# Layer norms of a two-layer transformer kernel: mean, rstd and the sum of squares read from PSUM, the low parts on GpSimd, and three preparations placed in the feed-forward

## What was changed

- Mean and rstd are no longer copied to SBUF: the mean is spread to another PSUM tile, and VectorE subtracts it and multiplies by rstd with PSUM as an operand. GpSimd's subtraction of the mean is gone. The sum of squares is accumulated in PSUM (the last add writes SBUF).
- GpSimd makes the low parts; VectorE no longer does.
- In the third norm GpSimd also subtracts the masked part, and ScalarE takes all four token sums of a pair, VectorE only the four maxima; VectorE forms the features of the next pair before the maxima of this one.
- Band matrix, mask load and the split of the third feed-forward weight block are placed in the feed-forward; weight blocks are split one block earlier.

```diff
 
 
-        third, region_d = weights_and_norm("_3", region_c)
+        (edge, band), at = row(region_c, ("edge", [P, 2 * EDGE + P], F32), ("band", [P, 2, 3, P], F32))
+        third, region_d = weights_and_norm("_3", region_c + 2 * NT * 4)
...
             sp.dma_start(up32[0:NR, :], a["up"]).then_inc(up_loaded, 16)
             for r in (NR, NR + 32):
                 sp.dma_start(up32[r:r + 1, :], a["b"]).then_inc(up_loaded, 16)
-            with sp.Fori(1, J // 2) as i:
+            sp.dma_start(edge[:, :], a["edge"]).then_inc(edge_loaded, 16)
+            for m in (2, 3):
+                stream(a["w"], N_F, J, m, m % 2)
+            sp.wait_ge(lowlo_ready, 1)
+            sp.wait_ge(up_lo, 2)
+            sp.dma_start(mask[:, :, :], m_dram.rearrange("p j b t -> p j (b t)")).then_inc(mask_loaded, 16)
+            with sp.Fori(2, J // 2) as i:
                 for par in range(2):
                     stream(a["w"], N_F, J, 2 * i + par, par)
...
+                            (st_done, 1), (olo_done, 1), (map_done, 4), (avg_done, 4), (sf_ready, 2), (gated, 2)):
                 pool.sem_inc(free, n)
 
             def add_sum(u, j, acc_s):
                 pool.wait_ge(sum_done, J * u + j)
                 nc.gpsimd.tensor_tensor(acc_s[:, :], acc_s[:, :], blk(x, j), ALU.add).then_inc(sum_done, 1)
 
-            def centre(u, mean, xc):
-
-                pool.wait_ge(mean_ready, u + 1)
-                for j in range(2):
-                    if u > 0:
-                        pool.wait_ge(yt_ready, J * u)
-                    centre_block(u, j, j, mean, xc)
-                with pool.Fori(1, J // 2) as i:
+            def low_parts(n0, yt):
+
+                with pool.Fori(0, J // 2) as i:
                     for par in range(2):
-                        pool.wait_ge(yt_ready, J * u + 2 * i + par - 1)
-                        centre_block(u, 2 * i + par, par, mean, xc)
-
-            def centre_block(u, j, par, mean, xc):
-                nc.gpsimd.tensor_tensor(xc[:, par, :], blk(x, j),
-                                        mean[:, :], ALU.subtract).then_inc(xc_ready, 1)
-
-
-            acc_s, acc_q, mean, rstd, sq, xc, yt = ln[1]
+                        m = 2 * i + par
+                        pool.wait_ge(yhi_ready, n0 + m + 1)
+                        pool.sem_inc(pool_passed, 1)
+                        nc.gpsimd.tensor_tensor(blk(y[:, 1], m), yt[:, par, :], blk(y[:, 0], m),
+                                                ALU.subtract).then_inc(ylo_ready, 1)
...
                     add_sum(u, m, acc_s)
 
             sums(1, ACC3B)
-            centre(1, mean, xc)
+            low_parts(J, yt)
             sums(2, ACC4 + 1)
 
-            pool.wait_ge(mean_ready, 3)
             pool.wait_ge(mask_loaded, 16)
             with pool.Fori(0, J // 2) as i:
                 for par in range(2):
-                    pool.wait_ge(yt_ready, 2 * J + 2 * i + par - 1)
-                    centre_block(2, 2 * i + par, par, mean, xc)
-                for par in range(2):
                     pool.wait_ge(yt_ready, 2 * J + 2 * i + par + 1)
-                    pool.wait_ge(map_done, 2 * i + par + 1)
-                    pool.wait_ge(avg_done, 2 * i + par + 1)
+                    pool.wait_ge(sf_ready, 2 * i + par + 1)
+                    pool.wait_ge(map_done, 4 * i + par + 1)
+                    pool.wait_ge(avg_done, 4 * i + par + 1)
+                    pool.sem_inc(pool_passed, 1)
                     nc.gpsimd.tensor_tensor(yt[:, par, :], blk(mask, 2 * i + par),
                                             blk(yf, 2 * i + par), ALU.mult).then_inc(cf_ready, 1)
+                for par in range(2):
+                    pool.wait_ge(cf_ready, 2 * i + par + 1)
+                    pool.wait_ge(map_done, 4 * i + par + 3)
+                    pool.wait_ge(avg_done, 4 * i + par + 3)
+                    pool.sem_inc(pool_passed, 1)
+                    nc.gpsimd.tensor_tensor(sq[:, par, :], blk(yf, 2 * i + par), yt[:, par, :],
+                                            ALU.subtract).then_inc(sf_ready, 1)
             pool.wait_ge(zeroed, 8)
             with pool.Fori(0, J) as m:
                 pool.wait_ge(x3_ready, m + 1)
                 add_sum(3, m, acc_s)
-            centre(3, mean, xc)
+            low_parts(2 * J, yt)
 
...
-            def std(u, rstd):
+            def std(u):
                 act.wait_ge(var_ready, u + 1)
                 nc.scalar.activation(tok[0:NQ, 3, :], tok[0:NQ, 2, :], ACT.Sqrt, bias=eps[0:NQ, 0:1]).then_inc(std_ready, 1)
-                act.wait_ge(rstd_spread, u + 1)
-                nc.scalar.activation(two(rstd[:, :]), acc[:, 2:4, 0:NH_TOK], ACT.Copy).then_inc(rstd_ready, 1)
...
                     split_o(2 * i + 1 + par, 1 - par)
                     squares(1, ACC3B, 2 * i + par, par)
             def split_f(k, par):
-                split_w(N_F + k, par, 3, ACC4 + k if not isinstance(k, int) or k > 1 else 0)
...
                 .then_inc(up_hi, 1)
             split_y(1, J, yt)
             split_f(1, 1)
...
 
-            with act.Fori(0, J // 2 - 1) as i:
+            with act.Fori(0, J // 2 - 2) as i:
                 for par in range(2):
                     squares(2, ACC4 + 1, 2 * i + par, par)
-                    split_f(2 * i + 2 + par, par)
-            for m in (J - 2, J - 1):
+                    split_f(2 * i + 3 + par, 1 - par)
+            for m in range(J - 4, J):
                 squares(2, ACC4 + 1, m, m % 2)
-            std(2, rstd)
+                if m == J - 4:
+                    split_f(J - 1, 1)
+            std(2)
...
                 split_w(N_L + n, n, 3, ACC5)
-            def channel_sum(kind, par, m, place):
+            def channel_sum(kind, par, m):
 
                 part = (yt, sq)[kind]
                 for b in range(NB):
-                    bank = place[:, b // 4, b % 4 * NQ:(b % 4 + 1) * NQ]
+                    h = b // 4
+                    place = (acc[:, h, :], (stp, pvo)[h][:, :], spill[:, 0, h, :], spill[:, 1, h, :])[2 * kind + par]
+                    bank = place[:, b % 4 * NQ:(b % 4 + 1) * NQ]
                     ins = nc.scalar.activation(bank, part[:, par, b * NQ:(b + 1) * NQ], ACT.Copy,
                                                accum_out=maps[:, 1, kind, bass.ds(m + 1, 1), b:b + 1].rearrange("p o b -> p (o b)"))
                 return ins
 
             act.wait_ge(map_zero, 1)
             with act.Fori(0, J // 2) as i:
-                act.wait_ge(avg_done, 2 * i + 2)
-                act.wait_ge(cf_ready, 2 * i + 1)
-                channel_sum(0, 0, 2 * i, acc[:, 0:2, :])
-                act.wait_ge(sf_ready, 2 * i + 1)
-                channel_sum(1, 0, 2 * i, acc[:, 2:4, :]).then_inc(avg_done, 1)
-                act.wait_ge(cf_ready, 2 * i + 2)
-                channel_sum(0, 1, 2 * i + 1, sco[:, :, :]).then_inc(avg_done, 1)
+                for kind, ready in enumerate((cf_ready, sf_ready)):
+                    for par in range(2):
+                        act.wait_ge(avg_done, 4 * i + 2 * kind + par + 1)
...
-            def spread_tokens(n, bank):
+                spread_tokens(4, acc, 2).then_inc(rstd_spread, 1)
+
+            def spread_tokens(n, place, bank):
 
                 for b in range(NB):
                     at = b % 4 * NQ
-                    mm = nc.tensor.matmul(acc[:, bank + b // 4, at:at + NQ], tok[0:NQ, n, b:b + 1].to_broadcast([NQ, P]),
+                    mm = nc.tensor.matmul(place[:, bank + b // 4, at:at + NQ], tok[0:NQ, n, b:b + 1].to_broadcast([NQ, P]),
                                           ident32[0:NQ, 0:NQ], start=True, stop=True)
                 return mm
...
 
             def ff_main(m, par):
                 pe.wait_ge(w_lo, N_F + m + 1)
-                product(2 - 2 * par, w16[3][:, par], y, J, more=True)
+                product(2 - 2 * par, w16[3][:, par], y, J, more=True).then_inc(main_done, 1)
 
...
         def _(dve):
-            def zero(acc_s, acc_q):
-                for t in (acc_s, acc_q):
-                    nc.vector.memset(t[:, :], 0.0).then_inc(zeroed, 1)
+            square_sum = sco[:, :, 0:NH_TOK]
+
+            def zero(acc_s):
+                nc.vector.memset(acc_s[:, :], 0.0).then_inc(zeroed, 1)
+                nc.vector.memset(square_sum, 0.0).then_inc(zeroed, 1)
 
             def add_squares(u, j, par, acc_q, sq):
+
                 dve.wait_ge(zeroed, 2 * u + 2)
                 dve.wait_ge(sq_ready, J * u + j + 1)
                 if not (isinstance(j, int) and u == 0 and j == 0):
                     dve.wait_ge(sqsum_done, J * u + j)
-                nc.vector.tensor_tensor(acc_q[:, :], acc_q[:, :], sq[:, par, :], ALU.add).then_inc(sqsum_done, 1)
-
-            def moments(u, mean):
+                last = isinstance(j, int) and j == J - 1
+                nc.vector.tensor_tensor(two(acc_q[:, :]) if last else square_sum, square_sum, two(sq[:, par, :]),
+                                        ALU.add).then_inc(sqsum_done, 1)
```

(213 more changed lines are left out.)

11 lines of the change are left out of this document (2 added, 9 removed).

## The program it belongs to

```python
def _layernorm(x, axis=-1, eps=1e-05):
    m = jnp.mean(x, axis=axis, keepdims=True)
    v = jnp.var(x, axis=axis, keepdims=True)
    return (x - m) / jnp.sqrt(v + eps)

# x (8, 100, 2048), context (8, 722, 2048), all float32
x = x + attention(_layernorm(x), context, Wq, Wk, Wv, Wo)      # 16 heads, 4 KV heads
x = x + ffn(_layernorm(x), W, b, A, B, gate_w, gate_b)         # x @ W.T + b + gated low rank
f = _layernorm(x)                                              # third norm: channel features
mask = top-k mask over the channels of the context
c, s = mask * f, (1 - mask) * f
A1, A2 = (sigmoid(relu(batch_norm(conv1d([max over tokens, mean over tokens of the part]))))
          for part in (c, s))
x = x + c * A1 + s * A2
x = x + mixture(_layernorm(x), A, B, Wr, br)                   # 8 heads of rank 16, routed
```

## Where the time went without the edit

| what | value |
|---|---|
| time, median of 3 runs | 2501.06 us (2500.76 to 2504.83) |
| the profiled execution: time / span | 2496.37 us / 2493.2 us |
| busy: TensorE, VectorE, ScalarE, GpSimd | 83%, 72%, 28%, 30% of the span |
| 0 to 50 us, first sums: a GpSimd add (L604) and a VectorE add (L1385) of a block | 2.4 us and 2.46 us |
| first norm, first to last block (L1408 to L1412) | 64.2 to 119.8 us |
| second norm, the same | 1804.5 to 1859.9 us |
| TensorE in the feed-forward, one block of 128 outputs | 17.26 us |
| third norm's spreads begin / band matrix / eight pairs / maps done | 2165.2 / 2170.5 to 2180.7 / 2180.6 / 2269.9 us |
| gating, a pair of blocks, with the squares for the fourth norm | 9.43 us |
| fourth norm, first to last block | 2380.6 to 2436.0 us |
| granted TensorE clock, 60 to 125 / 1780 to 1900 / 2180 to 2240 / 2380 to 2430 us | 0.68 / 0.71 / 0.50 / 0.57 |

### Profiler output for the unedited kernel

How to read it: one execution, slowest core, us unless ns; L and a number is a source line. 1 busy time by engine, 2 the same in 40 slices (tenths; PEclk the granted TensorE clock), 3 DMA queues, 4 the chain that set the end, 5 groups by cost and what they waited for, 6 DMA issues and landing times.

```text
span 2493.2 us, 33594 instructions
## 1 busy us (share of the span) xinstructions
PE 2057.1 (83%) x11770; PEld 1195.9 (48%) x11770; DVE 1793.5 (72%) x4322; ACT 710.4 (28%) x1451; POOL 752.6 (30%) x566
## 2 busy tenths in 40 slices
PE   1599889999999999999999998979668999700057
PEld 1255445555555555555555564545424555500033
DVE  7887677887978879788797886946682222387984
ACT  2211312323233232322323222323320111155620
POOL 6500021424233242432424221223250110184460
PEclk9699989999999999999999999989768999855558
DMA  5053454324233342323423125533300111200002
GB/s 223 0 225 131 164 158 126 90 60 145 65 106 93 75 135 71 110 86 69 134 68 110 54 62 194 187 111 114 106 17 34 68 50 50 90 0 0 2 0 106
DMA packets 137153, 229.85 MB, mean 92 GB/s; under 512 B 69250, under 2 KB 89986, under 8 KB 132226
## 3 DMA queue, kind: packets, MB, share of 16 engines
q1 hardware_dynamic: 132420, 220.04, 28.4%
q0 software_dynamic: 4608, 8.20, 1.3%
HBM read 191.89 MB, written 26.21 MB: 87 GB/s over the span
## 4 chain that ended last, share of the span: by engine, by line
PE 69%; DVE 19%; issue 5%; ACT 3%; DMA 2%; POOL 1%; DVEq 1%; ACTq 0%; SPq 0%; POOLq 0%
PE acc L1043 17%; PE acc L1084 15%; PE acc L1097 10%; PE acc L1198 7%; PE acc L1109 5%; PE stp L1156 4%; PE pvo L1171 4%; DVE over L1481 4%; DVE y L1412 3%; DVE acc_q L1385 3%; PE sco L1136 2%; DVE yt L1408 1%; PE acc L1031 1%; PE pvo L1017 1%; ACT y L748 1%
## 5 line engine op out<-in xcount | busy, mean ns | idle before, releaser
L1043 PE MATMUL acc<-y,w 128*128 128x400 f16 x2784 | 507.6, 345 | 60.3 <-DVE y L1412 55.8
L1481 DVE TENSOR_SCALAR_CACHE_REDUCE over<-t,best 128x622 f16<-128x622 f32 x640 | 522.0, 854 | 0.9
L1084 PE MATMUL acc<-c,wkv 128*128 128x411 f16 x2304 | 429.2, 339 | 20.4 <-DMA c<-latent_split 20.4
L640 POOL TENSOR_TENSOR p<-p,p 128x400 f16<-128x400 f32 (+1 forms) x224 | 217.3, 970 | 668.4 <-ACT p L843 667.9
L1043 PEld LDWEIGHTS acc<-y,w 128*128 128x128 f16 x2784 | 276.5, 100 | 289.0 <-DVE y L1412 63.1
L1097 PE MATMUL acc<-wkv,c 128*128 128x384 f16 (+1 forms) x1920 | 340.4, 329 | 0.0
L1084 PEld LDWEIGHTS acc<-c,wkv 128*128 128x128 f16 x2304 | 223.0, 98 | 199.3 <-issue 28.0
L841 ACT ACTIVATE p<-stp 128x400 f32<-128x400 f32 (+1 forms) x224 | 112.5, 502 | 643.6 <-PE stp L1156 640.7
L604 POOL TENSOR_TENSOR acc_s<-acc_s,x 128x800 f32<-128x800 f32 x64 | 136.9, 2140 | 421.9 <-DVE x L1733 272.9
L1097 PEld LDWEIGHTS acc<-wkv,c 128*128 128x128 f16 (+1 forms) x1920 | 187.1, 100 | 127.8 <-issue 14.0
L619 POOL TENSOR_TENSOR xc<-x,mean 128x800 f32<-128x800 f32 x64 | 158.1, 2490 | 106.8 <-DVE yt L1408 58.0
(11 more groups left out here) (196 smaller groups left out, 2828.5 us busy)
## 6 DMA issues: line engine op xcount, KB each, us to landing
t<-ctx SPq DMA_DIRECT2D x64, 722.0 KB, 4.4
c<-ctx SPq DMA_DIRECT2D x128, 361.0 KB, 3.8
w_a<-wo SPq DMA_DIRECT2D x32, 768.0 KB, 4.4
w<-w SPq DMA_DIRECT2D x16, 1024.0 KB, 4.8
w<-wq SPq DMA_DIRECT2D x12, 1024.0 KB, 6.6
x<-x SPq DMA_DIRECT2D x5, 1600.0 KB, 10.9
latent_split<-y SPq DMA_DIRECT2D x2, 3200.0 KB, 14.3
c<-latent_split SPq DMA_DIRECT2D x16, 400.0 KB, 6.8
```

What stands on the lines that cost most here:

```text
L640: nc.gpsimd.tensor_tensor(p16[0:w, k % 4, 1, :], p32[0:w, k % 2, :], p16[0:w, k % 4, 0, :], ALU.subtract).then_inc(plo_done, 1)
L1043: mm = nc.tensor.matmul(acc[0:rows, bank + h, 0:NH_TOK], wb[:, l, j, :], rhs[:, r, j, half(h)], start=(j == 0 and l == 0 and r == 0), stop ...
L1084: mm = nc.tensor.matmul(acc[:, K_BANK[m] + h, 0:SH], wkv[:, l, j, m * P:(m + 1) * P], c16[:, r, j, half(h, SH)], start=(j == 0 and l == 0 ...
L1481: nc.vector.tensor_scalar(over[:, side, :], t32[:, 2 * (q % TR) + side, NQ:NC], lst[:, side, probe:probe + 1], None, ALU.is_gt, ALU.add, a ...
```

## A guess before measuring

TensorE was taken to limit attention and the feed-forward, the cadence of a pair of blocks the norms. Savings of 55 + 5 + 10 + 7 + 25 + 11 = 113 us gave 2388 us, 2372 to 2410 in 8 of 10 cases.

## Measured

Run time went down by 5.2%.

The changed kernel takes 2372.31 us (median of 4 runs, 2370.55 to 2374.5), the kernel before 2502.94 us (4 runs, 2500.76 to 2504.96): 130.6 us less, a ratio of 0.9479 with a 95% interval of 0.9462 to 0.9495.

What follows compares the result with a forecast made beforehand.

Steps and rivals of the forecast that it cites:

- the mechanism of the forecast: Norms: a VectorE operation with its other operand in PSUM keeps its time inside a GpSimd run, as 0.97 us with one SBUF input.
- A pair of blocks in the norms: Norms: cadence of 7.46 us in the second norm falls to about 4.5; three norms from 55 to about 37 us each, 55 us saved.
- The third norm's pair: Third norm: cadence of 11.25 us becomes ScalarE's 32 sums of 0.27, near 8.9; 18 us in eight pairs, less 2 at the tail.
- Gating: Gating: 9.43 us becomes ScalarE's 7.8 us, 11 us saved.
- The first sums: First sums: GpSimd's adds without contention, 16 times 1.95 us instead of 2.58, 10 us saved.
- The band matrix: Third norm: the band matrix leaves the path, 9 us saved.
- The third weight block: Third weight block: its wait, of which the 2.30 us split is a part, goes, with some clock; 7 us saved.
- That every stage between only moves forward: Stages between the changed ones: bound by TensorE, they only move forward, so all of the 113 us is on the path.
- The forecast's way to the other side: Norms: PSUM operands don't free VectorE, operations take 2.5 us beside GpSimd, a pair over 10 us; kernel near 2580 us; slower 0.03.

## Review

### Why the prediction came out as it did

The main cause of the 130.6 us is that VectorE reads the mean, rstd and the running sum of squares from PSUM, so its operations no longer wait for GpSimd's, nor GpSimd's for them. Two runs show it. With mean and rstd copied to SBUF, order and split as in the change, the kernel took 2447.46 us, 75 us more (some 5 of them the copies themselves), and a pair of blocks in a norm 6.61 us instead of 4.2; with the sum of squares alone back in SBUF it took 2395.09 us, 23 us more. Together 98 of 130.6 us, if the two add up, which was not tried in one kernel. For the rest, the low parts' move to GpSimd and the earlier preparations were each undone alone (2395.17 and 2377.57 us); the third norm's new split among GpSimd, ScalarE and VectorE was not.

The prediction said that a VectorE operation with one operand in PSUM would run beside GpSimd at its own speed. Right: 0.98 us beside GpSimd, where one with two SBUF operands takes 2.46 to 2.67, and 0.94 to 0.99 with GpSimd idle. The page "SBUF — State Buffer" of the Trainium skill, section "Who interferes with whom", states that a VectorE instruction with two SBUF inputs contends with a GpSimd instruction that reads SBUF and that one with at most one SBUF input does not, as long as it is outside the 2-port performance modes; by that rule the mechanism of the forecast holds, and these rows agree.

The time, 2372.31 us, lies 16 us below the point forecast of 2388 us and 0.3 us inside its range, whose lower end was 2372; two of the four timed runs lie below that end (2370.55 and 2371.18). So the mechanism was right, and that the time still fell inside the range was in part luck. The terms of the sum, with what they measured:

- **A pair of blocks in the norms was put at 4.5 us.** It costs 4.2 us, and a norm 35.2 us instead of the forecast 37. The low part was priced at 1.9 us, GpSimd's time for two float32 inputs; with a float16 input it takes 1.70, and it lies in the chain that sets the cadence, once per pair: 0.2 of the 0.3 us. Three norms gave 60.9 us instead of 55.
- **The third norm's pair was put at ScalarE's 8.9 us.** It is ScalarE-bound as forecast, at 8.6 us, but for the first three pairs, which follow GpSimd at 7.0 us; features and maps gave 19.4 us instead of 16.
- **Gating, 11 us forecast, gave 12.9**: a pair of blocks takes 7.75 us, ScalarE's gates and squares, as forecast, where it took 9.43.
- **The first sums were put at 10 us and gave 7.6.** GpSimd's 16 adds, now at 1.89 us without contention, come every 2.02 us instead of the forecast 1.95, and one of them took 3.74 us: VectorE's split of the first weight block, which has two SBUF inputs and stood behind the sums before, now falls among them (29.5 to 32.7 us).
- **The band matrix, 9 us forecast** together with the copies, came as forecast: from the statistics to the first scaled block of the third norm the kernel takes 9.5 us less. That is not what its place alone is worth: with the band and the third weight block's split put back in the changed kernel that stretch grew by 4.2 us only, as the band itself takes 7.0 us without GpSimd's work beside it instead of 10.2, and 2 to 3 us of it fall into a wait that is there anyway.
- **The third weight block, 7 us, gave 7.8**; put back, it cost 5.4.
- **That every stage between only moves forward**, at no gain and no cost, did not hold in the traces. The untouched attention stage took 1406.1 us in the profiled execution of before and 1413.3 after; in those of four more kernels, each the changed one with a part undone, it took 1408.7 to 1414.0 us with the same work. TensorE's granted clock makes most of the difference. Single groups of 18 matmuls in the chain of waits take 4.2 to 5.6 us instead of 3.0, three in the trace of before and five in that of after, and the clock is down in them: 0.51 from 522 to 527 us after, 0.53 from 1300 to 1305.5 us, with 1.2 GHz and 2.4 GHz as its two levels. At the like place before (551.8 to 554.9 us) it was 1.00 and the group took 3.1 us, although TensorE had waited 3.00 us shortly ahead of it in both. These groups account for 5.5 of the 7.2 us. So the trace of before was on the short side of that spread, its time of 2496.37 us lies 6.6 us below the median of its timed runs, and the spans show 121.6 us saved where the medians show 130.6. That the timed runs of before spent those microseconds in attention was not shown, as they have no trace; in seven more runs of that kernel the two longest (2503.88 and 2504.78 us) had a mean granted clock of 0.905 and 0.903, the two shortest (2495.18 and 2495.66 us) one of 0.910 and 0.911.

GpSimd's taking over the low parts, which the prediction counted on, is worth less than the end of the mutual waits: with the low parts on VectorE and GpSimd idle a pair takes 5.40 us, six operations of 0.9 us, and the kernel 2395.17 us. So of the 3.2 us that a pair became shorter, VectorE doing all of it alone, with no GpSimd beside it, already gives 2.1 (7.46 to 5.40), and sharing the work gives 1.2 on top.

The forecast's way to the other side, VectorE held up beside GpSimd even with operands in PSUM, did not occur.

### What to carry to other kernels

When VectorE and GpSimd each show longer times beside the other than alone, look at how many inputs of VectorE's two-input operations lie in SBUF before moving work about: a broadcast that TensorE has put into PSUM anyway can be read there, a running sum can be kept there, and a copy "to have it in SBUF" costs its own time and makes every operation that reads it beside GpSimd slower. Take the price of a moved operation from a row with the same input types, and where a loop of few buffers sets the cadence, add up the engines in the loop, as each tenth of a microsecond counts once per pair. Parts of a change that share a cause don't add: the band matrix stood for 10.2 us on the path before, but put back into the changed kernel it cost 4.2.

### What the runs showed of the hardware

- GpSimd's subtraction of 128x800 takes 1.88 us with two float32 inputs and float32 output (two in 3.72 us, third norm) but 1.70 us with a float16 input and output, and 1.71 us with the float16 mask as input. That was not expected.
- A VectorE operation of 128x800 float32 takes 0.98 us whether its inputs are two in SBUF with GpSimd idle, one in SBUF and one in PSUM, or with the output in PSUM as well: VectorE's adds of the squares cost it no more with the sum in PSUM (1.00 us each, over the first sums).
- Beside GpSimd, VectorE's two-SBUF operation takes 2.46 to 2.67 us and GpSimd's own two operations 4.5 to 5.0 instead of 3.4 to 3.7: both sides lose.
- One SBUF input is not always enough: of the band matrix's two TENSOR_SCALAR of 128x384, with one tensor input in SBUF, one took 2.02 us beside GpSimd's subtractions in the kernel before (both 2.24 us), where the two take 0.62 us with GpSimd idle.

```profile
2170.50 2.24 DVE L1819 TENSOR_SCALAR band<-edge,taps 128x384 f32<-128x384 f32 x2
```

- The granted clock can fall inside a busy stage or not, with the same instructions ahead of it: after a wait of 3.00 us and two matmuls, 18 matmuls ran at 1.00 in 3.1 us in one execution and at 0.51 in 5.6 us in the other.
- The granted TensorE clock in the first norm was 0.66 before (64 to 120 us) and 0.90 after (55.5 to 90.6 us), at the same kind of matmul with shorter waits between the blocks; the queries that follow took 148.6 us instead of 150.5.
